# Second product of the experts: both halves of the split weights in one pass of 512 columns

## The chip, the cores and the metric

The kernel runs on one core of a Trainium2 chip. Its engines are TensorE (PE in the profile, with its weight loads as PEld), VectorE (DVE), ScalarE (ACT), GpSimd (POOL) and SyncE (SP), which issues most of the DMA transfers. Each engine has its own stream of instructions and waits for others through semaphores. The metric is the device time of one execution in microseconds (us), and lower is better. Before the change the median of three runs is 1349.45 us (1348.48 to 1351.08).

## The reference, cut to what matters

The input is 8 sequences of 512 tokens with 256 features. Two attention layers come first, then a layer norm and a mixture of eight experts, of which each token takes the two with the highest gate logits. The change is in the experts alone:

```python
# xs: 4096 tokens x 256, E = 8 experts, F = 1024 hidden columns
gate_logits = xs @ gate_w
topw, sel = jax.lax.top_k(gate_logits, 2)
topw = jax.nn.softmax(topw)
comb = (jax.nn.one_hot(sel, E) * topw[..., None]).sum(axis=1)
out = jnp.zeros_like(xs)
for i in range(E):
    h = _silu(xs @ w1[i]) * (xs @ w3[i])              # first product
    out = out + comb[:, i:i + 1] * (h @ w2[i])        # second product
```

Everything is in float32. A product is taken from operands that are split in two: a high part, which is the value rounded to float32r (the type of the operands here), and a low part, which is what the rounding left. Of the four products of parts the kernel takes three: high by high, high by low and low by high.

## The kernel before, in words

The first part of the program (`attend`) computes the attention layers, the gate and a table that sorts the 8,192 pairs of token and expert by expert. It writes the tokens, expert by expert, to a buffer in HBM, and starts to load the first expert's weights. The last part (`combine`) reads the summed outputs, normalises and adds. Between them stands `experts`, from about 668 to 1311 us.

**Tiles and chunks.** `experts` works on tiles of 256 sorted tokens, each of one expert. A tile goes through eight chunks f of 128 hidden columns. For a chunk, `first` (L1343) makes both halves of the first product with 12 passes of 256 columns (w1 and w3, two halves of the features, three products of parts) into one PSUM bank HB. ScalarE takes the silu of one half (gate_s, L1444). VectorE multiplies it with the other (prod, L1506), rounds it (hh, L1508) and makes the low part (lh, L1510). Then `second` (L1360) multiplies the chunk with w2: two halves m of the tokens, and for each three passes of 256 columns (hh by hi2, hh by lo2, lh by hi2), six in all, which add up over the eight chunks in a bank YB.

**The order on TensorE.** It is written out in `tile` (L1373): `first` of chunk f, then `second` of the chunk that is three back (LP = 3), so that at chunks 0, 1 and 2 the second products are those of the tile before. After chunk 4 the next tile's tokens are transposed (`turn_x`). The chunk's HB bank is one of four (RING = 4), so `first` waits (L1351) until prod of the chunk four back has been made, which is the last reading of that bank. hh and lh have four places as well. YB has three banks, one for each tile of a round, and `second` waits at chunk 3 (L1378) until the bank has been read.

**VectorE and ScalarE.** In the same order as TensorE they go chunk by chunk (L1435 and L1497). At chunk 3 ScalarE scales the outputs of the tile before with the tokens' weights, from YB to ysb (`evacuate`, L1422). At chunk 4 the next tile's tokens are split (lx, L1475) and the places for its outputs are worked out (`places`, four instructions of 2 columns). At chunks 4 and 6, and at 0 and 2 of the next tile, one quarter of the next tile's weights is split, if that tile has another expert than the one before it (`split`; table SPLIT): ScalarE waits until TensorE has done the second product that used the old quarter, and makes three high parts (L1405); VectorE then makes the three low parts (L1461). Both come ahead of the chunk's own silu and prod in their queues. In a tile with the same expert each engine still reads the table and branches (`where_fresh`).

**Rounds.** Each engine's program holds the tiles of a round side by side (UNROLL = 3): one round written out, a loop of the rounds that certainly have work, and a loop of rounds that run only if their first tile has work.

**Outputs.** GpSimd adds a scaled tile to the outputs in HBM with two scattered transfers (L1318), one tile after the other. When the last has landed, `combine` starts.

Of the kernel before, what the change touches and what calls it, by code (L numbers as in the profile page):

```python
# [24 lines left out]
P = 128  # L25
# [12 lines left out]
NTILES = 2 * NTOK // MT + E - 1  # L38
UNROLL = 3
# [1136 lines left out]
LP, RING = 3, 4  # L1176


def experts(nc, A, dram):


    with ExitStack() as ctx:
# [6 lines left out]
        def sem(name):  # L1189
            return ctx.enter_context(nc.semaphore(name))  # L1190
# [13 lines left out]
        hi2, lo2 = sb("hi2", [P, FC, D], F32R), sb("lo2", [P, FC, D], F32R)  # L1204
# [10 lines left out]
        HB = [pb(f"HB{n}", [P, 2 * MT]) for n in range(RING)]  # L1215
        XB = pb("XB", [P, DH * MT])
        YB = [pb(f"YB{n}", [P, MT // P, D]) for n in range(UNROLL)]
# [8 lines left out]
        l2_done, y_read = sem("l2_done"), sem("y_read")  # L1226
# [21 lines left out]

        def where_fresh(eng, j, work, otherwise):


            fresh = eng.value_load(fresh_i[0:1, bass.ds(j, 1)], min_val=0, max_val=1)
            with eng.If(fresh):
                work()
            with eng.Else():
                otherwise()

        def quarter(q):

            c, n = slice(HP * q, HP * (q + 1)), slice(HP // P * q, HP // P * (q + 1))  # L1260
            return ((raw1[:, :, c], hi1[:, :, c], lo1[:, :, c]), (raw3[:, :, c], hi3[:, :, c], lo3[:, :, c]),
                    (raw2[:, n, :], hi2[:, n, :], lo2[:, n, :]))

        @block.sync
        def _(sp):
# [29 lines left out]
            def tile(j, r, s):  # L1295
                ahead = (s + 2) % UNROLL
                load_x(j + 2, r if s == 0 else r + 1, ahead)
                load_weights(j + 1)
# [31 lines left out]
        def _(pe):  # L1330
# [12 lines left out]
            def first(j, s, f):  # L1343

                n, k, c = FC * j + f, f % RING, slice(f * P, (f + 1) * P)
# [4 lines left out]
                if not (isinstance(n, int) and n < RING):  # L1350
                    pe.wait_ge(gated, n - RING + 1)  # L1351
                for i, (hi, lo) in enumerate(((hi1, lo1), (hi3, lo3))):
                    out = HB[k][:, i * MT:(i + 1) * MT]
                    for a in range(DH):
                        for p, (w, x) in enumerate(((hi, hx), (hi, lx), (lo, hx))):
                            last = mm(out, w[:, a, c], x[:, s, a, :], start=(a == 0 and p == 0),  # L1356
                                      stop=(a == DH - 1 and p == 2))
                last.then_inc(h_psum, 1)

            def second(j, s, f):  # L1360
# [3 lines left out]
                for m in range(MT // P):  # L1364
                    for p, (h, w) in enumerate(((hh, hi2), (hh, lo2), (lh, hi2))):
                        last = mm(YB[s][:, m, :], h[:, k, m * P:(m + 1) * P], w[:, f, :],  # L1366
                                  start=(f == 0 and m == 0 and p == 0),
                                  stop=(f == FC - 1 and m == MT // P - 1 and p == 2))
# [4 lines left out]
            def tile(j, r, s):  # L1373
                for f in range(FC):
                    first(j, s, f)
                    if f >= LP:
                        if f == LP and not (isinstance(r, int) and r == 0):
                            pe.wait_ge(y_read, j - UNROLL + 1)  # L1378
# [16 lines left out]
        def _(act):  # L1395
# [26 lines left out]
            def evacuate(j, r, s):  # L1422
# [4 lines left out]
                for m in range(MT // P):  # L1427
                    last = nc.scalar.activation(ys[:, s, m, :], YB[s][:, m, :], ACT.Copy, scale=wsel[:, s, m:m + 1])  # L1428
                last.then_inc(y_read, 1)
# [5 lines left out]
            def tile(j, r, s):  # L1435
                for f in range(FC):
# [7 lines left out]
                    nc.scalar.activation(gate_s[:, k, :], HB[k][:, 0:MT], ACT.Silu).then_inc(silu_done, 1)  # L1444
# [9 lines left out]
        def _(dve):  # L1454
# [36 lines left out]

            split(0, 0)
# [4 lines left out]
            def tile(j, r, s):  # L1497
                for f in range(FC):
# [5 lines left out]
                    if not (isinstance(n, int) and n < RING):  # L1504
                        dve.wait_ge(l2_done, n - RING + 1)
                    v.tensor_tensor(prod[:, k, :], gate_s[:, k, :], HB[k][:, MT:2 * MT], ALU.mult).then_inc(gated, 1)  # L1506
# [4 lines left out]
                                    ).then_inc(h_lo, 1)  # L1511
                    if f == 4:
# [3 lines left out]
            tiles(dve, tile)  # L1516
# [206 lines left out]
```

## Time and profile before

| | us |
|---|---|
| median of the runs | 1349.45 (1348.48 to 1351.08) |
| the profiled execution | 1347.16 |
| its span, first to last instruction | 1345.4 |
| TensorE busy, weight loads busy | 1147.8, 967.0 |
| VectorE, ScalarE, GpSimd busy | 862.4, 603.2, 244.5 |
| passes of the second product | 1,728, of 256 columns |

The profile is of one execution. The busy time of an engine counts its instructions alone, not what its sequencer does (branches, table reads, waits). Matmuls are pipelined: a pass of 256 columns is shown with some 0.28 us, but the next one starts 0.114 to 0.118 us after it. So what a pass takes is read from starts, not from durations. In a timeline a row stands for one or more instructions of one kind that follow each other (xN), with its start, the time from the first one's start to the last one's end, and, in brackets, how long the engine stood idle before and what ended that.

### The profile page before, as it was taken

The page shows a single profiled execution, that of the slowest core. Times are in us where ns is not written, and L with a number is a line of the kernel's source. Part 1 is how long each engine was busy: PE and PEld are TensorE (multiplying, and loading weights), DVE is VectorE, ACT ScalarE, POOL GpSimd, SP SyncE. Part 2 cuts the span into 40 slices and gives each one's busy share as a digit, 9 for nine tenths or more (in the row PEclk, how much of TensorE's full clock was granted, in tenths as well). Part 3 has the DMA queues.
Part 4 walks back from the last instruction along what each step waited for, and adds up shares of the span by engine and source line. Part 5 has one row for each costly group of instructions (what it writes and reads, how often), then busy time and mean ns, then how long its engine had stood idle before and what let it go on. Part 6 is the DMA issues. An engine that isn't in the chain of part 4 may idle for free. (4 is left out here: it accounts for less than half of the span.)

```text
span 1345.4 us, 30069 instructions
## 1 busy us (share of the span) xinstructions
PE 1147.8 (85%) x9450; PEld 967.0 (72%) x9451; DVE 862.4 (64%) x2462; ACT 603.2 (45%) x1195; POOL 244.5 (18%) x219
## 2 busy tenths in 40 slices
PE   3679999888998997773199999999999999999960
PEld 1445556565656565553199999999999999999960
DVE  5446557768677767555465765857676767657537
ACT  4357776767576766441222423324232424233216
POOL 4110011113131311224201111111111111111110
PEclk9679999999899999876599999999999999999985
DMA  3668768868786868836832324141423333241216
GB/s 88 159 141 171 172 149 184 204 152 210 164 205 164 203 167 196 226 106 221 293 120 53 99 38 120 25 124 34 103 55 79 78 79 71 40 126 32 34 17 250
DMA packets 106230, 173.35 MB, mean 129 GB/s; under 512 B 9968, under 2 KB 74224, under 8 KB 102000
## 3 DMA queue, kind: packets, MB, share of 16 engines
q1 hardware_dynamic: 91504, 149.73, 43.2%
q0 software_dynamic: 13440, 17.97, 7.8%
q10 hardware_dynamic: 1152, 4.19, 0.8%
q8 instruction: 44, 0.72, 0.2%
q14 instruction: 90, 0.74, 0.2%
HBM read 112.69 MB, written 59.16 MB: 128 GB/s over the span
## 5 line engine op out<-in xcount | busy, mean ns | idle before, releaser
L1356 PE MATMUL HB<-hx,hi 128*128 128x256 f32 x1152 | 325.9, 283 | 2.3 <-DVE lx L1475 2.3
L1356 PE MATMUL HB<-lx,hi 128*128 128x256 f32 x1152 | 322.3, 280 | 0.0
L1356 PE MATMUL HB<-hx,lo 128*128 128x256 f32 x1152 | 322.2, 280 | 0.0
L828 ACT ACTIVATE probs<-SC 128x1024 f32<-128x1024 f32 (+2 forms) x288 | 251.9, 904 | 149.0 <-PE SC L616 93.4
L1444 ACT ACTIVATE gate_s<-HB 128x256 f32<-128x256 f32 x288 | 107.9, 382 | 346.5 <-PE HB L1356 346.5
L1356 PEld LDWEIGHTS HB<-hx,hi 128*128 128x128 f32 x1152 | 218.9, 190 | 2.7 <-DVE lo L1461 2.7
L1506 DVE TENSOR_TENSOR prod<-gate_s,HB 128x256 f32<-128x256 f32 x288 | 120.7, 419 | 155.2 <-ACT gate_s L1444 112.3
L1356 PEld LDWEIGHTS HB<-lx,hi 128*128 128x128 f32 x1152 | 217.3, 189 | 0.0
L1356 PEld LDWEIGHTS HB<-hx,lo 128*128 128x128 f32 x1152 | 217.1, 188 | 0.0
L1318 POOL DMA_INDIRECT ys<-ysb,dest_u x72 | 113.6, 1578 | 532.9 <-ACT ysb L1428 506.2
L1366 PE MATMUL YB<-hi,hh 128*128 128x256 f32 x576 | 162.3, 282 | 3.6 <-DVE lh L1510 3.0
L1366 PE MATMUL YB<-hi,lh 128*128 128x256 f32 x576 | 160.1, 278 | 0.0
L1366 PE MATMUL YB<-lo,hh 128*128 128x256 f32 x576 | 159.9, 278 | 0.0
L616 PE MATMUL SC<-QS,KS 128*128 128x256 f32 x608 | 122.7, 320 | 34.5 <-ACT probs L828 17.1
L616 PEld LDWEIGHTS SC<-QS,KS 128*128 128x128 f32 x608 | 97.8, 202 | 64.3 <-issue 33.7
L683 PE MATMUL OP<-probs,VA 128*32 128x192 f32 (+4 forms) x2048 | 142.9, 400 | 0.0
L1510 DVE TENSOR_TENSOR lh<-prod,hh 128x256 fp32r<-128x256 f32 x288 | 122.5, 425 | 9.8
L584 POOL TENSOR_TENSOR R<-R,T 128x320 f32<-128x320 f32 x64 | 55.4, 866 | 383.7 <-DVE T L1006 383.7
L1034 DVE STREAM_TRANSPOSE turned<-OP 128x512 f32<-128x512 f32 x64 | 45.6, 713 | 108.2 <-PE OP L683 108.1
L1366 PEld LDWEIGHTS YB<-hi,hh 128*128 128x128 f32 x576 | 108.6, 189 | 6.6 <-DVE lh L1510 6.2
L1366 PEld LDWEIGHTS YB<-lo,hh 128*128 128x128 f32 x576 | 108.7, 189 | 0.0
L1366 PEld LDWEIGHTS YB<-hi,lh 128*128 128x128 f32 x576 | 108.1, 188 | 0.0
(157 smaller groups left out, 1635.5 us busy)
## 6 DMA issues: line engine op xcount, KB each, us to landing
QS<-q_stack SPq DMA_DIRECT2D x64, 512.0 KB, 10.8
KS<-k_stack SPq DMA_DIRECT2D x64, 384.0 KB, 9.1
raw<-in_w SPq DMA_DIRECT2D x96, 256.0 KB, 3.3
q_stack<-hl_q SPq DMA_DIRECT2D x64, 256.0 KB
xg<-xs SPq DMA_DIRECT2D x38, 260.0 KB, 2.9
k_stack<-hl_k SPq DMA_DIRECT2D x32, 256.0 KB
ys<-pads SPq DMA_DIRECT2D x1, 4352.0 KB, 15.6
Hs<-in_x SPq DMA_DIRECT2D x8, 512.0 KB, 14.1
```

The source lines that it names most:

```text
L584: nc.gpsimd.tensor_tensor(R[:, t, :], R[:, t, :], T2[:, t % 2, :], ALU.add).then_inc(rot_ready, 1)
L616: return mm(spread(out[:, at:at + 1], [[stride, HPG], [1, 64]]), KS[:, g, version, kt * P:(kt + 1) * P], spread(q, [[S, HPG], [1, 64]]), s ...
L683: last = mm(OP[32 * h:32 * h + 32, kt * P:kt * P + w], VA[k % VRING][:, kt, g, :], weights(k, g, kt, h), start=(kt == 0 and l == 0), stop= ...
L828: return nc.scalar.activation(spread(probs[:, 0, at:at + 1], dst), spread(SC[c % 2][:, 512 * bank:512 * bank + 1], src), ACT.Exp, scale=SCALE)
L1034: v.transpose(turned[:, :], OP[:, :]).then_inc(op_read, 1)
L1318: nc.gpsimd.indirect_dma_start(dram["ys"], bass.IndirectOffsetOnAxis(ap=dest_u[:, s, m:m + 1], axis=0), ys[:, s, m, :], None, compute_op=A ...
L1356: last = mm(out, w[:, a, c], x[:, s, a, :], start=(a == 0 and p == 0), stop=(a == DH - 1 and p == 2))
L1366: last = mm(YB[s][:, m, :], h[:, k, m * P:(m + 1) * P], w[:, f, :], start=(f == 0 and m == 0 and p == 0), stop=(f == FC - 1 and m == MT // ...
L1444: nc.scalar.activation(gate_s[:, k, :], HB[k][:, 0:MT], ACT.Silu).then_inc(silu_done, 1)
L1506: v.tensor_tensor(prod[:, k, :], gate_s[:, k, :], HB[k][:, MT:2 * MT], ALU.mult).then_inc(gated, 1)
L1510: v.tensor_tensor(lh[:, k, :], prod[:, k, :], hh[:, k, :].bitcast(F32), ALU.subtract).then_inc(h_lo, 1)
```

## The change

w2's two parts are kept side by side in one buffer, for each chunk 256 columns of high parts and then 256 of low parts. A half m of the tokens then takes two passes in place of three: hh by both parts in one pass of 512 columns, and lh by the high part in one of 256. The first pass writes 512 columns, so the outputs of a half m fill a whole bank: the left 256 columns sum hh by high and lh by high, the right 256 sum hh by low. YB becomes two buffers of two banks (YBANKS = 2), HB has three banks for four (HBANKS = 3). ScalarE scales the right halves into ysb, and VectorE adds the scaled left halves to it (`merge`), at chunk 4 of the next tile, or behind the last tile. A round has six tiles.

```diff
-UNROLL = 3
-NTILES = 2 * NTOK // MT + E - 1
+UNROLL = 6
+NTILES = -(-(2 * NTOK // MT + E - 1) // UNROLL) * UNROLL
...
-LP, RING = 3, 4
+LP, RING, HBANKS, YBANKS = 3, 4, 3, 2
...
-        hi2, lo2 = sb("hi2", [P, FC, D], F32R), sb("lo2", [P, FC, D], F32R)
+        both2 = sb("both2", [P, FC, 2, D], F32R)
...
-        HB = [pb(f"HB{n}", [P, 2 * MT]) for n in range(RING)]
+        HB = [pb(f"HB{n}", [P, 2 * MT]) for n in range(HBANKS)]
...
-        YB = [pb(f"YB{n}", [P, MT // P, D]) for n in range(UNROLL)]
+        YB = [pb(f"YB{n}", [P, MT // P, 2 * D]) for n in range(YBANKS)]
...
+        def slot(s, f):
+            return (FC * s + f) % HBANKS
...
-                if not (isinstance(n, int) and n < RING):
-                    pe.wait_ge(gated, n - RING + 1)
+                if not (isinstance(n, int) and n < HBANKS):
+                    pe.wait_ge(gated, n - HBANKS + 1)
...
                 for m in range(MT // P):
-                    for p, (h, w) in enumerate(((hh, hi2), (hh, lo2), (lh, hi2))):
-                        last = mm(YB[s][:, m, :], h[:, k, m * P:(m + 1) * P], w[:, f, :],
-                                  start=(f == 0 and m == 0 and p == 0),
-                                  stop=(f == FC - 1 and m == MT // P - 1 and p == 2))
+                    out, c = YB[s % YBANKS], slice(m * P, (m + 1) * P)
+                    mm(out[:, m, :], hh[:, k, c], both2[:, f, :, :].rearrange("p k n -> p (k n)"),
+                       start=(f == 0), stop=False)
+                    last = mm(out[:, m, 0:D], lh[:, k, c], both2[:, f, 0, :], start=False, stop=(f == FC - 1))
...
-                        if f == LP and not (isinstance(r, int) and r == 0):
-                            pe.wait_ge(y_read, j - UNROLL + 1)
+                        if f == LP and not (isinstance(j, int) and j < YBANKS):
+                            pe.wait_ge(y_read, j - YBANKS + 1)
...
-                    last = nc.scalar.activation(ys[:, s, m, :], YB[s][:, m, :], ACT.Copy, scale=wsel[:, s, m:m + 1])
-                last.then_inc(y_read, 1)
+                    last = nc.scalar.activation(ys[:, s, m, :], YB[s % YBANKS][:, m, D:2 * D], ACT.Copy,
+                                                scale=wsel[:, s, m:m + 1])
+                last.then_inc(y_low, 1)
...
+            def merge(j, s):
+                dve.wait_ge(y_low, j + 1)
+                for m in range(MT // P):
+                    last = v.scalar_tensor_tensor(ys[:, s, m, :], YB[s % YBANKS][:, m, 0:D], wsel[:, s, m:m + 1],
+                                                  ys[:, s, m, :], ALU.mult, ALU.add)
+                last.then_inc(y_read, 1)
...
+                    if f == LP + 1 and not (isinstance(j, int) and j == 0):
+                        merge(j - 1, (s - 1) % UNROLL)
                     if f == 4:
                         x_low(j + 1, (s + 1) % UNROLL)
...
-            tiles(dve, tile)
+            j, _ = tiles(dve, tile)
+            merge(j, UNROLL - 1)
```

On TensorE, at chunk 3 of the first tile, the end of `first` and the first half m of the second product of chunk 0 stood so before the change (HB and YB are the PSUM banks; hx, lx the tokens' parts; hi, lo the weights' parts):

```order
L1356 MATMUL HB<-hx,hi 128x256
L1356 MATMUL HB<-lx,hi 128x256
L1356 MATMUL HB<-hx,lo 128x256
L1366 MATMUL YB<-hi,hh 128x256
L1366 MATMUL YB<-lo,hh 128x256
L1366 MATMUL YB<-hi,lh 128x256
```

and stand so after it (both is the buffer with the two parts side by side):

```order
L1360 MATMUL HB<-hx,hi 128x256
L1360 MATMUL HB<-lx,hi 128x256
L1360 MATMUL HB<-hx,lo 128x256
L1370 MATMUL YB<-both,hh 128x512
L1372 MATMUL YB<-both,lh 128x256
```

The first two passes of the half have become one of twice the width; the passes of `first` are as they were.

On VectorE, at chunk 4 of a tile, from the chunk's prod to that of chunk 5, before the change (places is the four instructions on second_f, wsel and dest_u):

```order
L1506 TENSOR_TENSOR prod<-gate_s,HB 128x256
L1508 CAST hh<-prod 128x256
L1510 TENSOR_TENSOR lh<-prod,hh 128x256
L1475 TENSOR_TENSOR lx<-XB,hx 128x512
L1485 TENSOR_TENSOR second_f<-own_f,xg 128x2
L1487 TENSOR_TENSOR second_f<-second_f,xg 128x2
L1489 TENSOR_TENSOR wsel<-second_f,xg 128x2
L1490 CAST dest_u<-xg 128x2
L1506 TENSOR_TENSOR prod<-gate_s,HB 128x256
```

and after it:

```order
L1518 TENSOR_TENSOR prod<-gate_s,HB 128x256
L1520 CAST hh<-prod 128x256
L1522 TENSOR_TENSOR lh<-prod,hh 128x256
L1500 SCALAR_TENSOR_TENSOR ysb<-YB,wsel,ysb 128x256 x2
L1480 TENSOR_TENSOR lx<-XB,hx 128x512
L1490 TENSOR_TENSOR second_f<-own_f,xg 128x2
L1492 TENSOR_TENSOR second_f<-second_f,xg 128x2
L1494 TENSOR_TENSOR wsel<-second_f,xg 128x2
L1495 CAST dest_u<-xg 128x2
L1518 TENSOR_TENSOR prod<-gate_s,HB 128x256
```

The two instructions of the merge stand between chunk 4's lh and the next tile's lx, and so ahead of chunk 5's prod.

## Rows read from the trace of the kernel before

**Rows 1.** The page's first part: busy time, share of the span, instructions of each engine.

```profile
PE 1147.8 (85%) x9450; PEld 967.0 (72%) x9451; DVE 862.4 (64%) x2462; ACT 603.2 (45%) x1195; POOL 244.5 (18%) x219
```

**Rows 2.** Busy time by window, the experts' stage; columns as the first line names them.

```profile
core 0: us, PE busy (x) PEld busy (x) DVE busy (x) ACT busy (x) POOL busy (x), PEclk, DMA share, GB/s
680.00:1299.00 619.00, 615.37 (x5271) 612.37 (x5270) 410.98 (x1123) 196.15 (x474) 110.49 (x70) 1.00 0.30 67
```

**Rows 3.** Waits of TensorE, 680 to 1300 us: us in total, times, longest.

```profile
PEld YB L1366 <- DVE lh L1510: 6.2, 14, 0.8
...
PE YB L1366 <- DVE lh L1510: 3.0, 8, 0.6
```

**Rows 4.** Groups of instructions by line, experts' stage: xcount | busy us, mean ns | idle before.

```profile
L1366 PE MATMUL YB<-hi,hh 128*128 128x256 f32 x576 | 162.3, 282 | 3.6 <-DVE lh L1510 3.0 <-issue 0.2
...
L1461 DVE TENSOR_TENSOR lo<-raw,hi 128x512 fp32r<-128x512 f32 x96 | 60.6, 687 | 41.4 <-ACT hi L1405 33.0 <-issue 8.4
```

**Rows 5.** Timeline of TensorE: first passes of three chunks that follow each other.

```profile
1002.12 0.28 PE L1356 MATMUL HB<-hx,hi 128*128 128x256 f32 x1
...
1004.17 0.28 PE L1356 MATMUL HB<-hx,hi 128*128 128x256 f32 x1
...
1006.30 0.28 PE L1356 MATMUL HB<-hx,hi 128*128 128x256 f32 x1
```

**Rows 6.** Timeline of TensorE in the attention: passes of 512 columns behind each other.

```profile
89.03 0.62 PE L623 MATMUL SC<-QS,KS 128*128 128x512 f32 x2
...
388.31 0.85 PE L623 MATMUL SC<-QS,KS 128*128 128x512 f32 x3
```

**Rows 7.** Timeline, ordinary tile: prod of chunk 5, and the chunk three later.

```profile
962.06 0.42 DVE L1506 TENSOR_TENSOR prod<-gate_s,HB 128x256 f32<-128x256 f32 x1
...
966.30 0.28 PE L1356 MATMUL HB<-hx,hi 128*128 128x256 f32 x1
```

**Rows 8.** Timeline of TensorE around a change of expert: tile 14, chunks 0 to 5.

```profile
913.87 0.28 PE L1356 MATMUL HB<-hx,hi 128*128 128x256 f32 x1
...
916.00 0.28 PE L1356 MATMUL HB<-hx,hi 128*128 128x256 f32 x1
...
917.91 0.38 PE L1366 MATMUL YB<-hi,hh 128*128 128x256 f32 x1 [0.38 <-DVE lh L1510]
918.13 0.28 PE L1366 MATMUL YB<-lo,hh 128*128 128x256 f32 x1
...
920.84 0.28 PE L1356 MATMUL HB<-hx,hi 128*128 128x256 f32 x1
...
922.64 0.28 PE L1366 MATMUL YB<-lo,hh 128*128 128x256 f32 x1
...
925.64 0.36 PE L1356 MATMUL HB<-hx,hi 128*128 128x256 f32 x1
```

**Rows 9.** Timeline of VectorE there: tile 13 from chunk 4, tile 14.

```profile
911.75 0.43 DVE L1510 TENSOR_TENSOR lh<-prod,hh 128x256 fp32r<-128x256 f32 x1
912.10 0.69 DVE L1475 TENSOR_TENSOR lx<-XB,hx 128x512 fp32r<-128x512 f32 x1
...
913.25 0.42 DVE L1506 TENSOR_TENSOR prod<-gate_s,HB 128x256 f32<-128x256 f32 x1
...
914.84 1.90 DVE L1461 TENSOR_TENSOR lo<-raw,hi 128x512 fp32r<-128x512 f32 x3 [0.38 <-issue]
916.65 0.42 DVE L1506 TENSOR_TENSOR prod<-gate_s,HB 128x256 f32<-128x256 f32 x1
...
917.43 0.43 DVE L1510 TENSOR_TENSOR lh<-prod,hh 128x256 fp32r<-128x256 f32 x1
...
921.16 0.41 DVE L1506 TENSOR_TENSOR prod<-gate_s,HB 128x256 f32<-128x256 f32 x1
...
925.66 0.41 DVE L1506 TENSOR_TENSOR prod<-gate_s,HB 128x256 f32<-128x256 f32 x1
```

**Rows 10.** Timeline of ScalarE: the scaling of the last tile.

```profile
1299.75 0.84 ACT L1428 ACTIVATE ysb<-YB,wsel 128x256 f32<-128x256 f32 x2 [3.07 <-PE YB L1366]
```

**Rows 11.** Timeline of TensorE in the attention: passes of 8 columns.

```profile
269.25 1.95 PE L746 MATMUL PR<-gate,FT 128*128 128x8 f32 x16 [1.08 <-ACT FT L926]
```

More of the change, by code:

```diff
@@ L1225, in experts @@
         dest_v, dest_ready, x1_in = sem("dest_v"), sem("dest_ready"), A["x1_in"]
-        l2_done, y_read = sem("l2_done"), sem("y_read")
+        l2_done, y_low, y_read = sem("l2_done"), sem("y_low"), sem("y_read")
         STORE = 16 * MT // P
@@ L1261, in quarter @@
             return ((raw1[:, :, c], hi1[:, :, c], lo1[:, :, c]), (raw3[:, :, c], hi3[:, :, c], lo3[:, :, c]),
-                    (raw2[:, n, :], hi2[:, n, :], lo2[:, n, :]))
+                    (raw2[:, n, :], both2[:, n, 0, :], both2[:, n, 1, :]))
         @block.sync
@@ L1296, in tile @@
                 ahead = (s + 2) % UNROLL
-                load_x(j + 2, r if s == 0 else r + 1, ahead)
+                load_x(j + 2, r if s + 2 < UNROLL else r + 1, ahead)
                 load_weights(j + 1)
@@ L1343, in first @@
             def first(j, s, f):
-                n, k, c = FC * j + f, f % RING, slice(f * P, (f + 1) * P)
+                n, c = FC * j + f, slice(f * P, (f + 1) * P)
                 if f % 2 == 0:
@@ L1349, in first @@
                     pe.wait_ge(x_lo, j + 1)
-                if not (isinstance(n, int) and n < RING):
-                    pe.wait_ge(gated, n - RING + 1)
+                if not (isinstance(n, int) and n < HBANKS):
+                    pe.wait_ge(gated, n - HBANKS + 1)
                 for i, (hi, lo) in enumerate(((hi1, lo1), (hi3, lo3))):
-                    out = HB[k][:, i * MT:(i + 1) * MT]
+                    out = HB[slot(s, f)][:, i * MT:(i + 1) * MT]
                     for a in range(DH):
@@ L1443, in tile @@
                         act.wait_ge(gated, n - RING + 1)
-                    nc.scalar.activation(gate_s[:, k, :], HB[k][:, 0:MT], ACT.Silu).then_inc(silu_done, 1)
+                    nc.scalar.activation(gate_s[:, k, :], HB[slot(s, f)][:, 0:MT], ACT.Silu).then_inc(silu_done, 1)
                     if f == LP and not (isinstance(j, int) and j == 0):
@@ L1505, in tile @@
                         dve.wait_ge(l2_done, n - RING + 1)
-                    v.tensor_tensor(prod[:, k, :], gate_s[:, k, :], HB[k][:, MT:2 * MT], ALU.mult).then_inc(gated, 1)
+                    v.tensor_tensor(prod[:, k, :], gate_s[:, k, :], HB[slot(s, f)][:, MT:2 * MT], ALU.mult).then_inc(gated, 1)
                     dve.wait_ge(gated, n + 1)
```

## The prediction

> **What bounds the kernel now.** I read the busy shares first, then the stretch of the experts, then the waits inside it, then single instructions around a wait. Over the whole span TensorE is the busiest engine [rows 1]. In the experts' stage, from 680 to 1299 us, it is busy 615.37 of 619.00 us at a granted clock of 1.00, the higher of its two levels (2.4 GHz), while VectorE is busy 411 us and ScalarE 196 us [rows 2]. So the stage's length is TensorE's work plus the few microseconds in which it waits. All those waits but a few tenths are of one kind: the second product waits for lh, the low part of the hidden chunk that VectorE writes, 3.0 us seen at the matmuls and 6.2 us at the weight loads [rows 3].
>
> The second product has 576 passes of each of its three kinds, and the weights' low parts are made 96 times, three for a quarter [rows 4]. With 16 passes of a kind to a tile that is 36 tiles; with twelve low parts to an expert, eight experts, of whom seven follow another. The seventh round of six would begin at tile 36, which the kernel before would have run in its own next round and did not, so after the change 36 tiles run as well.
>
> TensorE's pace: chunks begin at 1002.12, 1004.17 and 1006.30 [rows 5], 2.05 and 2.13 us for 18 passes, that is 114 and 118 ns for a pass of 256 columns. Both come by turns throughout the stage, on average 116 ns. What decides between them no row tells.
>
> **The change part by part.**
>
> *The wide pass.* In 576 places (36 tiles, 8 chunks, 2 halves of the tokens) two passes of 256 columns become one of 512; the columns streamed stay the same, and one weight load goes. Is a wide pass cheaper than two narrow ones? The trace has passes of 512 columns with operands of the same type in the attention scores: three in 0.85 us and two in 0.62 us, so one more costs 0.23 us [rows 6]. Two narrow passes cost 2 x 116 = 232 ns. I take nothing gained. Bounds: one column a cycle at 2.4 GHz would be 213 ns, which saves 576 x 19 ns = 10.9 us; two passes at the slow pace would be 237 ns, which costs 576 x 5 ns = 2.9 us. I take 0.23 us because it is measured on this very form.
>
> The Trainium skill ("TensorE: Matmul & The Clock Gate", Back-to-back issue gap) gives N/2.4 + 2.5 ns for a pass at the full clock, 216 ns at 512 columns and 109 ns at 256. The narrow passes of rows 5 take 5 to 9 ns more than that, and the wide ones of rows 6 some 14 ns more, so this trace does not follow it; by it the wide pass would save, as an estimate, 576 x 16 ns = 9 us.
>
> *Three HB banks for four.* Chunk n may now be started once the product (prod) of chunk n-3 is made, where n-4 did before. In an ordinary tile this is free: prod of a tile's chunk 5 ends at 962.06 + 0.42 = 962.48, and the chunk three later starts at 966.30 [rows 7], 3.8 us later. Around a change of expert it is not, since VectorE then makes the next expert's low parts between the chunks and falls behind. Take the one from tile 13 to 14 [rows 8, 9].
>
> *The merge.* VectorE gets two instructions per tile, each reading 256 columns of a YB bank. The nearest row is prod, which also reads 256 columns of PSUM: 0.42 us; back to back, an instruction of that length holds the next off for 0.35 us (lh at 911.75, lx at 912.10) [rows 9]. So a merge costs between 0.70 and 0.84 us, if nothing hides it; I take 0.80. Queued behind it on VectorE are lx and the four small instructions of the next tile's places, and then prod of chunk 5. In an ordinary tile rows 7 cover it by 3.8 us; were that cover gone, it would cost 36 x 0.8 = 29 us. Around the change of expert rows 9 show VectorE without a gap but those of its own sequencer (0.38 us), so there everything behind the merge is 0.80 us later. Its other wait, for ScalarE's scaling of the low half, is for work of chunk 3, a chunk earlier.
>
> *Both together, step by step* (a wait that ends lets TensorE start 0.05 us after VectorE's instruction: lh ends at 917.43 + 0.43 = 917.86, the pass starts at 917.91; and the pass after it comes 0.10 us late, 0.22 for 0.12) [rows 8, 9]:
> 1. Chunk 0 of tile 14 starts at 913.87. It now needs prod of chunk 5, 913.25 + 0.42 = 913.67, plus 0.80 and 0.05: 914.52. With 0.10 behind it TensorE is 0.75 us late.
> 2. Chunk 1 starts at 916.00, now 916.75. It needs prod of chunk 6, 916.65 + 0.42 = 917.07, plus 0.85: 917.92. Its 12 passes (115 ns each, 1.38 us) and 0.10 end at 919.40. Before, TensorE waited here too, but behind those passes, for lh: the second product's next pass came at 918.13, as if it had begun at 918.01. That wait is swallowed, and the loss against before is 919.40 - 918.01 = 1.39 us.
> 3. Chunk 3 starts at 920.84, now 922.23; it needs prod of chunk 0, 921.16 + 0.41 + 0.85 = 922.42. Passes and 0.10 end at 923.90, against 922.64 - 0.12 = 922.52 before: the loss stays at 1.38 us.
> 4. Chunk 5 starts at 925.64, now 927.02, and prod of chunk 2 ends at 925.66 + 0.41 + 0.80 = 926.87: no wait.
>
> So a change of expert costs 1.39 us. The same steps with no merge give 0.59 us for the bank alone; the rest is the merge. Seven changes: 9.7 us, between 4.1 (merges hidden) and 10.0 (0.84 us each).
>
> *The rest.* Two banks of outputs instead of three: TensorE waits at a tile's chunk 3 for the merge that came at chunk 4 of the tile before, most of a tile (17 us) earlier: nothing. Rounds of six: as many tiles and half the jumps back, at which rows 3 show no wait now; nothing. POOL's scatter starts about a chunk (2.1 us) later in its tile, and it is busy only 110 of 619 us [rows 2]: nothing. After the last tile there is no cover: ScalarE's scaling starts at 1299.75 [rows 10], the scatter waits for it, and now for a merge too: 0.80 and 0.05, some 0.9 us.
>
> *Sum.* 0 + 9.7 + 0.9 = 10.6 us on the profiled execution's 1347.16 us (span 1345.4): 1357.8. The median of the runs, 1349.45, lies 2.3 us above that execution, so I predict 1360.0 us.
>
> **The rivals.**
>
> *The narrow passes are held up by their weight loads* (the side of not slower). Passes of 8 columns come 0.11 to 0.12 us apart, 16 in 1.95 us [rows 11], so a load alone sets about the pace that a 256-column pass has. If the load is what paces the narrow ones, a wide pass hides it, and where it streams one column a cycle it saves up to 10.9 us: 1349 us. It decides from 218 ns for the wide pass, where 7.8 us are saved and the loss is within 0.2%. Against it stand the 0.23 us of rows 6. The page's rule above would give 1351.
>
> *The pace.* The turns of 2.05 and 2.13 us hang on something that the new order of passes may shift. All chunks at the quick one: 288 x 0.04 = 11.5 us less, 1348.5. All at the slow one: 1371.5. For it: the order of loads and passes does change in every chunk. Against: rows 5 show both within one tile, taking turns in the same order of work.
>
> *The merges are hidden* around the changes of expert too, because something ahead of them lets VectorE catch up: 4.1 + 0.9 us, 1354.5. Against it: rows 9 have no gap to catch up in.
>
> **How the numbers follow.** The forecast has a chance of 0.57 (its own range 1356 to 1364), hidden merges 0.06, slow pace 0.07; paced by loads 0.16, quick pace 0.14. A difference of 0.2%, 2.7 us, is about what a measurement of this kernel tells from none. The first three are slower: 0.70. The last two end near 1349, and where both hold at 1338: I give 0.18 to no difference and 0.12 to faster. The range for 8 in 10 reaches from 1347, down to those two, to 1368, most of the way to the slow pace.
>
> **What would show it.** The wide pass near 0.23 us behind another, and chunks of about 2.05 to 2.13 us. TensorE's waits no longer on lh but on prod, at chunks 0, 1 and 3 behind a change of expert, some 0.6, 1.2 and 0.2 us, and none in ordinary tiles. The merge at 0.42 us an instruction. VectorE's busy time up by some 30 us with no effect outside the changes. The prediction is wrong if a wide pass takes under 218 ns, if chunks are all at one pace, or if ordinary tiles wait.

## The result and the profile after

The changed kernel takes 1386.74 us (median of six runs, 1383.01 to 1389.94) where the kernel before takes 1350.08 (six runs, 1348.48 to 1352.23). The ratio is 1.0281, with a 95% interval from 1.0257 to 1.0305: 2.8% slower, some 37 us. Forecast were 1360.0 us and a range from 1347 to 1368. The direction was right; the loss is 3.5 times as large. The profiled execution took 1389.51 us, its span is 1386.5.

The page's first part answers to [rows 1]:

```profile
PE 1168.2 (84%) x8874; PEld 957.7 (69%) x8874; DVE 894.6 (65%) x2534; ACT 604.2 (44%) x1195; POOL 242.9 (18%) x218
```

There are 576 matmuls fewer, VectorE is 32 us busier (72 merges), and TensorE is busy for longer with fewer instructions. Windows (the columns as in [rows 2]): the stage of [rows 2], a stretch at tile 18, and the end of the stage.

```profile
680.00:1299.00 619.00, 605.38 (x4495) 575.30 (x4495) 424.51 (x1142) 191.25 (x460) 102.86 (x66) 0.99 0.31 68
1003.00:1013.00 10.00, 6.78 (x40) 6.23 (x39) 5.83 (x13) 2.80 (x8) 0.00 (x0) 0.77 0.01 2
1326.00:1341.00 15.00, 7.22 (x34) 5.81 (x32) 2.99 (x8) 1.61 (x4) 1.82 (x2) 0.77 0.18 22
```

TensorE stands idle 619.00 - 605.38 = 13.6 us in the same stretch (3.6 before). In the two short stretches, of 10 and 15 us, it is busy 6.78 and 7.22, and the mean granted clock is 0.77. The waits, against [rows 3] (us in total, times, longest):

```profile
PE HB L1360 <- DVE prod L1518: 13.6, 16, 3.2
PE YB L1370 <- issue: 6.3, 1, 6.3
```

The wait on lh is gone, as forecast, and the first product's wait on prod has come. But one of its 16 waits is 3.2 us long, and there is a single wait of 6.3 us that the profile puts down to nothing that it shows ("issue"). In the kernel before, the same place, ahead of the second products of the last three chunks, has the only wait of this kind, the 0.2 us of the first line of [rows 4]:

```profile
1297.19 0.38 PE L1366 MATMUL YB<-hi,hh 128*128 128x256 f32 x1 [0.23 <-issue]
```

**The pace.** Timeline of TensorE in an ordinary tile, against [rows 5]: the first passes of two chunks of the first product, and the passes of a second product ahead of them.

```profile
957.80 0.39 PE L1370 MATMUL YB<-both,hh 128*128 128x512 f32 x1
958.04 0.28 PE L1372 MATMUL YB<-both,lh 128*128 128x256 f32 x1
958.15 0.39 PE L1370 MATMUL YB<-both,hh 128*128 128x512 f32 x1
958.39 0.28 PE L1372 MATMUL YB<-both,lh 128*128 128x256 f32 x1
958.50 0.28 PE L1360 MATMUL HB<-hx,hi 128*128 128x256 f32 x1
...
959.94 0.39 PE L1370 MATMUL YB<-both,hh 128*128 128x512 f32 x1
...
960.64 0.28 PE L1360 MATMUL HB<-hx,hi 128*128 128x256 f32 x1
```

The wide passes take 0.24 us and the narrow ones behind them 0.11: what was forecast. But the twelve passes of the first product, which the change does not touch, take 959.94 - 958.50 = 1.44 us, 120 ns each, in this chunk and in all others; the turns of 114 and 118 ns are gone.

**The change of expert.** TensorE and VectorE from tile 13 to 14, against [rows 8, 9]:

```profile
923.40 0.87 DVE L1500 SCALAR_TENSOR_TENSOR ysb<-YB,wsel,ysb 128x256 f32<-128x256 f32 x2
924.18 0.68 DVE L1480 TENSOR_TENSOR lx<-XB,hx 128x512 fp32r<-128x512 f32 x1
...
925.39 0.41 DVE L1518 TENSOR_TENSOR prod<-gate_s,HB 128x256 f32<-128x256 f32 x1
...
925.85 0.38 PE L1360 MATMUL HB<-hx,hi 128*128 128x256 f32 x1 [0.34 <-DVE prod L1518]
...
929.49 0.39 PE L1360 MATMUL HB<-hx,hi 128*128 128x256 f32 x1 [1.24 <-DVE prod L1518]
```

The merge holds the next instruction off for 924.18 - 923.40 = 0.78 us (forecast 0.80), and TensorE starts 0.05 us behind prod, at chunks 0 and 1.

**Tile 18**, the first tile of the fourth round of six:

```profile
1006.10 0.28 PE L1372 MATMUL YB<-both,lh 128*128 128x256 f32 x1
1007.32 1.29 DVE L1466 TENSOR_TENSOR lo<-raw,hi 128x512 fp32r<-128x512 f32 x2 [3.62 <-issue]
...
1009.13 0.42 DVE L1518 TENSOR_TENSOR prod<-gate_s,HB 128x256 f32<-128x256 f32 x1
...
1009.60 0.58 PE L1360 MATMUL HB<-hx,hi 128*128 128x256 f32 x1 [3.22 <-DVE prod L1518]
...
1010.41 0.41 PE L1360 MATMUL HB<-hx,hi 128*128 128x256 f32 x1
1010.62 0.41 PE L1360 MATMUL HB<-lx,hi 128*128 128x256 f32 x1
```

VectorE stands 3.62 us ahead of the low parts of an expert's last quarter, and waits for nothing that the profile shows. TensorE has no slack there (the expert changes at this tile too) and waits 3.22 us for prod. After that it runs at the lower level of its clock (granted clock 0.50 from 1009.6 to 1015.1 us): passes come 0.21 us apart (1010.41, 1010.62).

**The end of the stage.** Before the second products of the last three chunks, behind the seventh round that is not run, and the outputs of the last tile, against [rows 10]:

```profile
1335.38 0.79 PE L1370 MATMUL YB<-both,hh 128*128 128x512 f32 x1 [6.34 <-issue]
...
1339.75 0.84 ACT L1432 ACTIVATE ysb<-YB,wsel 128x256 f32<-128x256 f32 x2 [10.99 <-PE YB L1372]
1340.62 0.88 DVE L1500 SCALAR_TENSOR_TENSOR ysb<-YB,wsel,ysb 128x256 f32<-128x256 f32 x2 [10.62 <-ACT ysb L1432]
```

From that scaling on the rest of the span is 1386.5 - 1339.75 = 46.8 us where it was 1345.4 - 1299.75 = 45.7: the tail merge costs 1.1 us.

**Where the 41 us of the two spans are**, from the starts of TensorE's instructions (a stall is what a gap between two starts has over a pass): passes of the first product 3456 x (119.74 - 116.24) = 12.1 us; second product 1.3; stalls 23.6 for 6.3, 17.3; passes at the lower clock 5.4 more; a later start of the stage 2.9; after the last pass 1.2. That is 40.2. The start of the stage lies between 665.7 and 674.1 us in all the traces of this study, in no order that goes with an edit, so its 2.9 are put down to no part of the change.

### The profile page after: what moved, and what is told of

It reads as the page before. It is cut to its first block and busy times, and to the rows that moved or that the text cites. A ratio compares the mean times of both kernels' runs of the same rounds, so it can differ in the third digit from the quotient of the medians.

```text
span 1386.5 us, 28651 instructions
## 1 busy us (share of the span) xinstructions
PE 1168.2 (84%) x8874; PEld 957.7 (69%) x8874; DVE 894.6 (65%) x2534; ACT 604.2 (44%) x1195; POOL 242.9 (18%) x218
## 5 line engine op out<-in xcount | busy, mean ns | idle before, releaser
L1360 PE MATMUL HB<-hx,hi 128*128 128x256 f32 x1152 | 333.0, 289 | 16.3 <-DVE prod L1518 13.6
L1360 PE MATMUL HB<-lx,hi 128*128 128x256 f32 x1152 | 326.9, 284 | 0.0
L1370 PE MATMUL YB<-both,hh 128*128 128x512 f32 x576 | 216.8, 399 | 6.3 <-issue 6.3
L1360 PEld LDWEIGHTS HB<-hx,lo 128*128 128x128 f32 x1152 | 220.4, 191 | 0.0
L1372 PE MATMUL YB<-both,lh 128*128 128x256 f32 x576 | 161.4, 280 | 0.0
L1370 PEld LDWEIGHTS YB<-both,hh 128*128 128x128 f32 x576 | 109.1, 189 | 20.4 <-issue 6.7
L1034 DVE STREAM_TRANSPOSE turned<-OP 128x512 f32<-128x512 f32 x64 | 45.7, 714 | 109.4 <-PE OP L683 109.4
L1372 PEld LDWEIGHTS YB<-both,lh 128*128 128x128 f32 x576 | 110.4, 192 | 0.0
L727 PE MATMUL PR<-W,xT 128*128 128x384 f32 x256 | 98.9, 522 | 5.6 <-ACT xT L888 4.1
L1520 DVE CAST hh<-prod 128x256 fp32r<-128x256 f32 x288 | 90.0, 313 | 9.8
```

Source lines behind the costliest of these rows:

```text
L727: last = mm(pr[:, 0:NPROJ], xT[:, f, t * P:(t + 1) * P], W[l][:, f, :], start=(f == 0), stop=(f == DH - 1))
L1370: mm(out[:, m, :], hh[:, k, c], both2[:, f, :, :].rearrange("p k n -> p (k n)"), start=(f == 0), stop=False)
L1372: last = mm(out[:, m, 0:D], lh[:, k, c], both2[:, f, 0, :], start=False, stop=(f == FC - 1))
L1520: v.tensor_copy(hh[:, k, :], prod[:, k, :]).then_inc(h_hi, 1)
```

## Experiments

Theories at the start: (1) the pace comes from where the operands lie in their partitions, since the larger buffers of the change (xg, wsel, dest_u) push hx, lx, hh and lh along; (2) it comes from the new order of passes; (3) the long stalls come from rounds of six. By the sizes of the buffers, hx, lx, hh and lh begin 64 bytes off a multiple of 128 in the kernel before and 96 bytes off in the changed one. The weights' parts begin at a multiple of 128 in both. All ratios are to the kernel before (1348.6 to 1349.6 us beside these runs).

### Place or order, and rounds alone

An unused buffer of 8 floats, one line ahead of hx, is the whole edit of before_off32 and after_on64. before_six has it too, beside rounds of six alone, which share the three old YB banks (its edit is cut: NTILES and the loading of tokens as in the change, and the bank that ScalarE reads, are not shown):

```diff
+        sb("pad", [P, 8])
         hx, lx = sb("hx", [P, UNROLL, DH, MT], F32R), sb("lx", ...
```
```diff
-UNROLL = 3
+UNROLL = 6
-                    for p, (h, w) in ...: last = mm(YB[s][:, m, :], ...
+                    for p, (h, w) in ...: last = mm(YB[s % 3][:, m, :], ...
-                            pe.wait_ge(y_read, j - UNROLL + 1)
+                            pe.wait_ge(y_read, j - 3 + 1)
```

before_off32: 

> The kernel before, with one unused buffer of 8 floats ahead of hx, so that hx, lx, gate_s, prod, hh, lh and ysb begin 32 bytes further, 32 bytes off a multiple of 64 as in the changed kernel; nothing else differs. Theory 1 (the pace of TensorE's passes hangs on where these operands begin): all passes of the first product come at 119 to 120 ns on average where they came at 116, a tile lasts 17.55 us where it lasted 17.16, and 36 tiles cost 36 x 0.39 = 14 us: about 1364. Theory 2 (the pace hangs on the new order of passes, the wide pass or the PSUM banks): nothing changes, 1350 within 2.

Measured: 1357.59 us, ratio 1.0059 [1.0039, 1.0078]. Passes come 118.3 ns apart: the place alone, with not one instruction moved, costs 8 us. Theory 2 falls as the only cause; theory 1 was some 6 us too high.

after_on64: 

> The changed kernel, with the same unused buffer of 8 floats, by which hx and the buffers behind it begin at a multiple of 64 bytes again, as in the kernel before. Theory 1 (start of the operands): a tile is back from 17.55 to about 17.16 us, some 14 us less: about 1373. Theory 2 (new order, wide pass or banks): nothing changes, 1387 within 2.

Measured: 1383.87, ratio 1.0254 [1.0237, 1.0271]: 3 us less than the changed kernel, not 14. Passes at 118.6 ns. "A multiple of 64" is not the quick place.

before_six: 

> The kernel before with rounds of six tiles alone (42 places in the tables, the last seventh round not run; the three YB banks are shared by tiles 0 to 5 in turn; operands begin at a multiple of 64 bytes); narrow passes, four HB banks, no merge. Theory 3 (the longer program of a round costs time where TensorE jumps to code it has not run just before): the stalls that the changed kernel showed at the start of the experts (about 3 us), at tile 18 (3.2 us of idle and some 3.5 us at half clock) and ahead of the last second products (6.5 us, and 2 us at half clock) are here too, with the pace of the kernel before: 1350 + 18 = 1368. Rival (those stalls come from the three HB banks, the merge or the change of expert next to them, and rounds cost nothing, as predicted): 1350 within 3.

Measured: 1378.49, ratio 1.0223 [1.0203, 1.0242]: rounds of six at this place cost 29 us, more than forecast. The stalls are there, and the pace is slow as well, 119.0 ns, though no pass is wide and the operands begin at a multiple of 64. They begin at a multiple of 128 as well, as the weights do, where those of the kernel before are 64 off. That gave theory 1b: what counts is the place within 128 bytes.

after_on64_narrow: in after_on64, the wide pass as two passes again.

```diff
-                    mm(out[:, m, :], hh[:, k, c], both2[:, f, :, :].rearrange("p k n -> p (k n)"), ...
+                    for i in range(2):
+                        mm(out[:, m, i * D:(i + 1) * D], hh[:, k, c], both2[:, f, i, :], ...
```

> The changed kernel with operands at a multiple of 64 bytes, and with each wide pass of 512 columns taken apart into two of 256, into the same two banks; all else (three HB banks, merge, rounds of six) as in the changed kernel. It differs from the kernel after_on64 by the wide pass alone. As predicted (a wide pass takes what two narrow ones take, 0.23 us): within 3 us of after_on64. Rival (weight loads hold up narrow passes): 576 x 10 ns = 6 us or more slower than after_on64. Rival (the wide pass slows the passes around it): some 14 us faster, if after_on64 is still at the slow pace.

Measured: 1394.15, ratio 1.0317 [1.0274, 1.0360]: 10 us slower than after_on64, so at this place the wide pass is a gain. From starts, second products take 204.7 us narrow and 198.9 wide: 5.8 us, since a narrow pass takes 118.5 ns here and a wide one 228. The rest is stalls ahead of four of the five later rounds' first passes (2.3 to 3.7 us each), which after_on64 does not have there: TensorE's round is longer by 96 passes and their loads.

### Place within 128 bytes

The same pad with 16 and 32 floats in the kernel before, and with 24 in the changed one and in the one with rounds of six alone:

```diff
+        sb("pad", [P, 16])      # before_pad64; 32 in before_pad128; 24 in after_at64 and before_six_at64
         hx, lx = sb("hx", ...
```

before_pad64: 

> The kernel before with an unused buffer of 16 floats (64 bytes) ahead of hx. The weights' parts begin at a multiple of 128 bytes; in the kernel before hx, lx, hh and lh begin 64 bytes off one, here at a multiple of 128 like the weights. Theory 1b (the pace hangs on where tokens' parts and weights' parts stand to each other within 128 bytes; 64 apart is the quick place): passes at about 119 ns as in the rounds-of-six kernel, whose operands begin at a multiple of 128 too, 5184 x 2.8 ns = 14 us: about 1362. Rival 1a (multiples of 64 are enough, and the slow pace of the rounds-of-six kernel has another cause): 1350 within 3. Rival 2 (the pace is a phase that any shift of code or data draws anew): anywhere between.

Measured: 1365.70, ratio 1.0121 [1.0064, 1.0177]. Every pass of the first and second product takes 120 ns, without turns: in this timeline of TensorE twelve take 861.82 - 860.38 = 1.44 us.

```profile
860.38 0.28 PE L1357 MATMUL HB<-hx,hi 128*128 128x256 f32 x1
...
861.82 0.28 PE L1367 MATMUL YB<-hi,hh 128*128 128x256 f32 x1
```

before_pad128: 

> The kernel before with an unused buffer of 32 floats (128 bytes) ahead of hx: the buffers behind it are moved, but stand within 128 bytes as before. Theory 1b (place within 128 bytes): the kernel before's pace by turns, 114 and 118 ns, mean 116.2, and 1350 within 3. Rival 2 (any shift draws the pace anew): another pattern of passes, and a time that may be up to 14 us more.

Measured: 1347.30, ratio 0.9996 [0.9970, 1.0022]. Turns of 114 and 118 ns, mean 115.7. Buffers have moved by 128 bytes, and nothing has changed.

after_at64: 

> The changed kernel with an unused buffer of 24 floats ahead of hx, so that hx, lx, hh and lh stand 64 bytes off a multiple of 128, as in the kernel before. Theory 1b: passes of the first product at 116.2 ns for 119.7, 3456 x 3.5 ns = 12 us less than the changed kernel's 1387: about 1375. Rival (the six-tile round's longer program sets the slow pace, not the addresses): 1384 to 1387.

Measured: 1376.13, ratio 1.0194 [1.0133, 1.0254]: 10.6 us off the changed kernel, passes of the first product at 115.6 ns. At the pace of the kernel before, a change of expert can be compared with the forecast: the stalls at six of them (tile 18 left out, where a round begins as well) are 13.05 us, where the kernel before has 4.41. That is (13.05 - 4.41) / 6 = 1.44 us each; forecast were 1.39. The forecast counted the pass behind a stall as well, which comes some 0.1 us late; so counted it is (15.0 - 5.7) / 6 = 1.55.

before_six_at64: 

> The kernel before with rounds of six alone, and hx, lx, hh and lh 64 bytes off a multiple of 128, as in the kernel before. Theory 1b: the pace of 116.2 ns is back, 5184 x 2.8 ns = 14.5 us less than the 1378.5 that rounds of six took at a multiple of 128: about 1364; what is left over 1350 are the stalls at the starts of rounds and ahead of the last second products. Rival (the longer program sets the pace): 1378 within 3.

Measured: 1365.02, ratio 1.0123 [1.0072, 1.0174], passes at 116.2 ns. So rounds of six cost 16 us by themselves, with an interval of some 7 us either way. The profiled execution is the slowest of the four, 1373.32 us. The waits of its TensorE, and those of VectorE on nothing that the profile shows, the latter also in the kernel before (the last row; us in total, times, longest):

```profile
PE HB L1357 <- issue: 8.2, 4, 2.2
PE YB L1367 <- DVE lh L1511: 5.0, 7, 2.9
PE YB L1367 <- issue: 3.7, 1, 3.7
...
DVE lo L1462 <- issue: 12.4, 21, 5.1
```
```profile
DVE lo L1461 <- issue: 8.4, 21, 0.9
```

The four are ahead of the first pass of tiles 12, 18, 24 and 30, each the first of a round: TensorE itself stands still behind the jump back. VectorE's longest such wait is 5.1 us for 0.9 (3.6 in the changed kernel). It is not at a jump back but some 8 us into tile 18, ahead of a split of weights; of the seven changes of expert this is the only one in the first tile of a round of six. TensorE's 2.9 us for lh are its consequence. The 3.7 us is the end of the stage. With the clock at its lower level behind some of these stops (granted clock 0.83 from 1003 to 1013 us), passes lose another 5 us against before.

The Trainium skill ("Runtime: NRT & Kernel Launch", Instruction fetch mechanics) says that an engine holds only a small part of its program, 2,048 instructions on TensorE and 512 on most others, refilled in blocks of 256, and that a taken branch to a target outside the window that is held makes the engine wait until the target is fetched. Counted in the program, a round's passes, transposes and their loads are 888 instructions on TensorE in rounds of three, 1,776 in rounds of six with narrow passes and 1,584 with wide ones, waits not counted. In the traces TensorE stops at the jump back with the longest of the three, not with the others. That the longest stops fits the page's rule in kind; but 1,776 is under its 2,048, so the figure alone does not explain the stop, and no run here measures what an engine holds. That the stops are fetches is therefore not shown.

### Three HB banks, the merge, the seventh round

before_hb3 (cut: ScalarE and VectorE read the same bank):

```diff
-        HB = [pb(f"HB{n}", [P, 2 * MT]) for n in range(RING)]
+        HB = [pb(f"HB{n}", [P, 2 * MT]) for n in range(HBANKS)]      # 3
-                    pe.wait_ge(gated, n - RING + 1)
+                    pe.wait_ge(gated, n - HBANKS + 1)
-                    out = HB[k][:, i * MT:(i + 1) * MT]
+                    out = HB[(FC * s + f) % HBANKS][:, i * MT:(i + 1) * MT]
```

> The kernel before with three HB banks in place of four, and nothing else changed. As predicted: 0.59 us at each of the seven changes of expert, with waits of TensorE on prod at the chunks there, 4.1 us: about 1353.5. Rival (the rounding and splitting of VectorE hides it, or the loss is larger with no merge behind it): 1350 within 1.5, or 1357 and more.

Measured: 1352.74, ratio 1.0030 [1.0012, 1.0048], +4.0 us. The waits have moved from lh to prod:

```profile
PE HB L1356 <- DVE prod L1506: 7.2, 8, 1.0
```

The stalls at the same six changes are 7.92 us for 4.41: 0.58 each more, forecast 0.59.

after_at64_merge3:

```diff
-                    if f == LP + 1 and not (isinstance(j, int) and j == 0):
+                    if f == LP and not (isinstance(j, int) and j == 0):
                         merge(j - 1, (s - 1) % UNROLL)
```

> The changed kernel with operands 64 bytes off a multiple of 128 (1376), and with merge one chunk earlier, at chunk 3 of the next tile, ahead of the split of the next expert's first quarter. If the merge costs its 0.8 us at a change of expert because it stands behind the split in VectorE's queue, and VectorE has time at chunk 3: 7 x 0.8 = 5.6 us less, about 1370.5. Rival (VectorE is as late whichever chunk takes the merge, since the work up to the next tile's chunk 1 is the same): 1376 within 2. Second rival: at chunk 3 VectorE has to wait for ScalarE's scaling in every tile, and prod of chunk 4 with it: slower than 1376.

Measured: 1365.51, ratio 1.0126 [1.0090, 1.0162]. The median is 10.6 us lower, the span 5.0 (1372.8 to 1367.8). The stalls at the six changes are 7.89 us, the same as with three banks and no merge: at chunk 3 the merge costs a change of expert nothing, since VectorE has time there and has none behind the split at chunk 4.

after_at64_no7:

```diff
-            with eng.Fori(SURE, NTILES // UNROLL) as r:
-                live = eng.value_load(live_i[0:1, bass.ds(r * UNROLL, 1)], min_val=0, max_val=1)
-                with eng.If(live):
-                    for s in range(UNROLL):
-                        tile(r * UNROLL + s, r, s)
```

> The changed kernel with operands 64 bytes off a multiple of 128 (1376), without the code of the conditional seventh round, which has no work with these inputs (it leaves out tiles 36 to 41, which other inputs could need). If TensorE's 6.8 us of standing still ahead of the last three chunks' second products, and the half clock behind it (12 passes, some 2 us), come from jumping over the code of a round that was not run: 8 to 9 us less, about 1367.5. Rival (it is the wait for VectorE's or ScalarE's last work of the tile, or the end of the loop before it): 1376 within 2.

Measured: 1360.09, ratio 1.0102 [1.0065, 1.0138]. The only wait of TensorE that is left in the stage is this one:

```profile
PE HB L1356 <- DVE prod L1514: 14.9, 16, 3.1
```

The median is 16.0 us lower, the span 14.4 (1372.8 to 1358.4). The stop of 6.6 us is gone, with the passes at the lower clock behind it: 7.1 and 1.8 us of the span. Another 5.5 us of the lower span are an earlier start of the stage, within its scatter, so the stop is worth about 9 us, as forecast. Code that is not run costs this time by standing where it has to be jumped over. The wait at this place is 0.23 us in the kernel before, 3.5 and 3.7 in before_six and before_six_at64, 4.4 in after_on64_narrow, and 5.9 to 6.6 in the kernels with wide passes and a seventh round; why those wait longer is open.

### What has to stand apart

before_offsets: four floats between the tiles of hx and of lx.

```diff
+        xw = DH * MT + 4
-        hx, lx = sb("hx", [P, UNROLL, DH, MT], F32R), ...
+        hx_all, lx_all = sb("hx", [P, UNROLL * xw + 16], F32R), ...
+        hx, lx = ([t[:, n * xw:n * xw + DH * MT].rearrange("p (a n) -> p a n", a=DH) for n in range(UNROLL)] ...
```

> The kernel before with the tokens' parts hx and lx at another place within 128 bytes for each tile of a round: 32 bytes off a multiple of 128 for tiles 0, 3, 6, ..., 48 for tiles 1, 4, 7, ... and 64 for tiles 2, 5, 8, ... (hh and lh at 64, weights' parts at 0, as before). One trace then gives the pace of the first product's passes at each place. Known from other kernels: 120 ns at 0, 116 at 64, 118.3 at 96. Theory 1b in its plain form (64 apart is best, and it falls off to both sides): 118 at 32, between at 48, 116 at 64. Rival (one of the untried places is quicker than 64, down to the 113.4 ns of the best chunks): then the kernel before can be made faster by that place.

Measured: 1353.92 in one run. Mean paces are 119.1 ns at 32, 116.1 at 48 and 117.7 at 64. No place clearly beats the kernel before (48 is level with it), and 64 gave 117.7 where it had given 116.2: a miss for "the place of the tokens' parts decides". What the turns had in common was that they changed where the two products meet. There the kernel before streams one operand while it loads another that begins at the same place: hx (64) while hh (64) is loaded, and w2's parts (0) while w1's (0) are loaded. Inside a product the two are always 64 apart. Theory 1c: each such meeting shifts a phase that then lasts. Test: all streamed operands at 64, all loaded ones at 0.

```diff
+        sb("pad1", [P, 16])
         hi2, lo2 = sb("hi2", [P, FC, D], F32R), sb("lo2", [P, FC, D], F32R)
+        sb("pad2", [P, 16])
         hx, lx = sb("hx", ...
+        sb("pad3", [P, 16])
         hh, lh = sb("hh", ...
```

before_apart: 

> The kernel before with the operands placed so that every operand that is streamed through TensorE (the tokens' parts hx and lx, and w2's parts hi2 and lo2) begins 64 bytes off a multiple of 128, and every operand that is loaded as weights (w1's and w3's parts, hh and lh) at a multiple of 128. In the kernel before, hi2 and lo2 stand at 0 and hh and lh at 64, so that twice in a chunk, where the first product's passes give way to the second's and back, a pass streams one operand while the next one's is loaded from the same place within 128 bytes. Theory 1c (a pass is held up where what it streams and what is loaded beside it stand at the same place within 128 bytes, and the phase it is left in lasts): no slow chunks are left, all 5184 passes at 113.4 ns for 116.2, 14 us less: about 1335. Rival (only the place of the tokens' parts against the first product's weights counts, and the turns of 114 and 118 have another cause): 1349 within 3, turns as before. Second rival (moving hh, lh and w2 draws a worse phase): 1352 to 1365.

Measured: 1339.57 us, ratio 0.9935 [0.9914, 0.9956], faster than both kernels. TensorE's timeline, a chunk from its first pass to the next chunk's:

```profile
858.56 0.28 PE L1359 MATMUL HB<-hx,hi 128*128 128x256 f32 x1
...
859.92 0.28 PE L1369 MATMUL YB<-hi,hh 128*128 128x256 f32 x1
...
860.60 0.28 PE L1359 MATMUL HB<-hx,hi 128*128 128x256 f32 x1
```

18 passes in 2.04 us, 113.3 ns each, in both products and in nearly every chunk. Only the one behind the transposes of the next tile still takes 117.8 in 25 tiles of 36. The passes give back 12.9 us, and 2.1 of them go to longer waits for lh at the changes of expert. This agrees with theory 1c, but all three buffers moved at once, so no run says which of them counts.

The same in the changed kernel, where pad1 stands ahead of both2 and pad2 has 8 floats; after_apart_merge3 has the merge at chunk 3 as well.

```diff
+        sb("pad1", [P, 16])
         both2 = sb("both2", [P, FC, 2, D], F32R)
```

after_apart: 

> The changed kernel with the same placing: tokens' parts and both2 64 bytes off a multiple of 128, w1's and w3's parts, hh and lh at one. Theory 1c: first product at 113.4 ns for the 115.6 it had with 64 for the tokens and hidden parts alone (3456 x 2.2 = 7.6 us), wide and narrow passes of the second product together 5 ns quicker per pair (576 x 5 = 2.9 us): about 1376 - 10.5 = 1365.5. Rival (as for the kernel before): 1376 within 3.

Measured: 1376.04, ratio 1.0217 [1.0181, 1.0254]: no gain over after_at64. The first product's passes take 116.5 ns (turns of 113.9 and 117.8), wide ones 231.8. A miss: with a wide pass in every half, this placing does not keep the quick pace.

after_apart_merge3: 

> The changed kernel with this placing and the merge at chunk 3: the two repairs together, 10.5 us of pace by theory 1c and 5.2 us that the merge at chunk 3 gave in the trace: about 1360. If it is still slower than the kernel before with the same placing by 20 us or more, what is left belongs to the rounds of six (about 16 us) and the three HB banks (4 us), and the wide pass gives nothing back. Rival (with quicker passes TensorE only waits longer for VectorE): 1370 and more.

Measured: 1371.68, ratio 1.0159 [1.0124, 1.0194], 32 us above before_apart. The stalls at changes of expert are small again, the pace is not quick. No variant of the changed kernel with all its rounds came below 1365 us.

## Why the prediction missed

By its own steps:

*The wide pass, nothing gained: nearly right.* 0.23 us was taken; it took 0.234 in the changed kernel and 0.231 in after_at64, where three narrow passes of the kernel before (348 ns) face a wide and a narrow one (350). At a slow place it is a gain of 6 us (after_on64_narrow). The rival of passes held up by their loads needed 218 ns or less and did not come true (by the prediction's own terms 576 x 14 ns = 8.1 us, not 7.8). The rule of the Trainium skill that was weighed there ("TensorE: Matmul & The Clock Gate", Back-to-back issue gap, 216 ns) is not what these traces show: 228 to 234 ns.

*Three banks and merge at a change of expert, 1.39 us, of which 0.59 for the bank: nearly right where the pace is that of before.* 1.55 and 0.58 were measured, both with the late passes. In the changed kernel itself it is 1.26 us; that its slower passes leave VectorE more time to catch up would explain this, and no run tests it. The rival of hidden merges did not come true, but at chunk 3 they are hidden.

*Two YB banks, POOL, tail: right.* No wait for y_read appears; the tail costs 1.1 us for 0.9.

*Rounds of six, nothing: wrong, and the largest miss.* "Half the jumps back, at which rows 3 show no wait now" took the cost of a jump from rounds of three for that of rounds of six, and passed over the 0.2 us of "issue" in [rows 4], the small form of the stop at the end of the stage. Alone rounds of six cost 16 us (1.0123 [1.0072, 1.0174]): stops at the start of rounds, VectorE's at tile 18, a stop ahead of the last second products that comes from code not run, and the lower clock behind such stops. In the changed kernel's own trace it is the 3.2 us at tile 18, the 6.3 at the end and 5.4 at the lower clock, some 15. The rule on branches (above) bears on this step and was not weighed.

*"Passes of the first product are as they were": wrong.* The slow pace was a rival with a chance of 0.07, argued from the order of passes, and that mechanism is not the main one: in after_at64 the new order runs at 115.6 ns. The buffers of the longer round move hx, lx, hh and lh by 32 bytes within 128. Undone, it gives 10.6 us back. The place is not all, though: 96 bytes off, passes take 118.3 ns in before_off32 and 119.7 in the changed kernel, and at a multiple of 128 they take 118.6, 119.0 and 120.0 in three kernels.

In sum: rounds 16, place 11, and what is left of the change (after_at64 less before_six_at64, 1376.1 - 1365.0) 11, together 38 for a measured 37. The medians scatter so that each of these parts is known to some 7 to 11 us either way. The last is what was forecast as 10.6, and the trace of after_at64 bears it out: 1.55 us at each of six changes, and the tail. Not settled: why wide passes keep the slow phase in after_apart, and what the phase is; the runs show which places bring it, not what in the chip holds it.

## What to carry to other kernels

When a change alters the size of a buffer, note where every operand behind it now begins: here 32 bytes cost more than any instruction that was added. Streamed operands 64 bytes away from loaded ones within 128, over all products that follow each other, made a tuned kernel 0.65% faster without touching an instruction; in the changed kernel, with wide passes, the same placing gained nothing. Price a longer loop body by its jumps, also those over code that does not run, and put added work where an engine's slack is, here one chunk ahead of the split, not behind it.

## What was not expected of the hardware

- Matmul passes of 256 columns of float32r took 120.0 ns with all operands at a multiple of 128 bytes, 114 and 118 by turns with tokens' and hidden parts 64 off, 113.3 with all streamed operands 64 off and all loaded ones at 0, and 118.3 with 96 off (119.7 so in the changed kernel's first product).
- A jump over the code of one round of six tiles that was not run stopped TensorE for 6.6 us in after_at64 and 3.7 in before_six_at64, and over one of three tiles for 0.23; a jump back to the start of a round of six narrow tiles stopped it for 1.8 to 2.2 in before_six_at64. VectorE stood up to 5.1 us in the first tile of such a round, ahead of a split of weights.
- After the stop of 3.22 us at tile 18 the granted clock was 0.50 for 5.5 us and passes came 0.21 us apart, the lower level of the clock.
